# x turned on VectorE in 32x32 blocks instead of on TensorE, and TensorE's order of layers changed in five of nine units

**Profiler page.** The page is one execution under the profiler, slowest core; times in us unless marked ns, Lnnn a source line. Parts: engine busy times, 40 slices in busy tenths (PEclk is TensorE's granted clock), DMA queues, the critical chain, the costliest instruction groups (busy, mean ns, idle before and its releaser), DMA issues. The chain is left out here.

```text
span 255.6 us, 4240 instructions
## 1 busy us (share of the span) xinstructions
PE 215.9 (84%) x1786; PEld 145.3 (57%) x1786; DVE 138.2 (54%) x116; ACT 65.2 (26%) x149; POOL 159.2 (62%) x164
## 2 busy tenths in 40 slices
PE   0469999995869999999992999999449999998495
PEld 0347577753537666676671567576236657765274
DVE  2379999994963931950960079069103945312400
ACT  2502736624021133133131122312211131222111
POOL 4877778878777777777777777777777770000000
PEclk9958999998999999999999599999957999999957
DMA  5999999959379649929939900898920000000000
GB/s 179 266 362 367 425 327 269 395 222 252 91 195 389 133 113 354 247 60 316 290 65 352 252 9 9 226 324 242 295 36 9 7 7 4 0 3 0 3 0 0
DMA packets 20740, 45.34 MB, mean 177 GB/s; under 512 B 5770, under 2 KB 14195, under 8 KB 17395
## 3 DMA queue, kind: packets, MB, share of 16 engines
q1 hardware_dynamic: 15584, 43.76, 53.1%
q0 software_dynamic: 5120, 1.32, 4.3%
q10 hardware_dynamic: 18, 0.01, 0.0%
HBM read 39.80 MB, written 5.28 MB: 176 GB/s over the span
## 5 line engine op out<-in xcount | busy, mean ns | idle before, releaser
L304 POOL DMA_INDIRECT e_nat<-in_tbl_dram,ids x160 | 159.0, 994 | 51.4 <-issue 48.5
L487 DVE TENSOR_TENSOR prod<-x_odd,bank 128x2048 f32<-128x2048 f32 (+1 forms) x25 | 44.9, 1855 | 46.8 <-issue 37.7
L487 DVE TENSOR_TENSOR prod<-x_even,bank 128x2048 f32<-128x2048 f32 x20 | 44.3, 2281 | 45.4 <-issue 42.0
L596 PE MATMUL bank<-prod,c_all 128*32 128x256 f32 (+1 forms) x720 | 43.7, 359 | 5.7 <-DVE prod L487 5.7
L612 PE MATMUL bank<-z,late 128*128 128x256 f32 (+1 forms) x144 | 42.9, 428 | 0.0
L524 PE MATMUL bank<-late,small_parts 125*64 125x512 bf16 x216 | 33.1, 407 | 5.8 <-DVE late L466 5.4
L466 DVE TENSOR_SCALAR late<-x_odd,const 125x2048 bf16<-125x2048 f16 x54 | 36.3, 744 | 2.7 <-DMA x_odd<-idx 2.0
L596 PEld LDWEIGHTS bank<-prod,c_all 128*32 128x32 f32 x720 | 21.2, 109 | 22.1 <-DVE prod L487 9.3
L622 PE MATMUL bank<-h,late 128*128 128x256 f32 (+1 forms) x144 | 31.9, 379 | 0.0
L612 PEld LDWEIGHTS bank<-z,late 128*128 128x128 f32 x144 | 26.7, 219 | 6.5 <-issue 0.9
L524 PEld LDWEIGHTS bank<-late,small_parts 125*64 125x64 bf16 x216 | 19.6, 116 | 17.6 <-issue 7.2
(11 more groups left out here) (49 smaller groups left out, 138.4 us busy)
## 6 DMA issues: line engine op xcount, KB each, us to landing
x_even<-x_by_f SPq DMA_DIRECT2D x12, 1024.0 KB, 10.1
x_odd<-x_by_f SPq DMA_DIRECT2D x12, 1024.0 KB, 8.2
x_by_f<-x_t SPq DMA_DIRECT2D x8, 640.0 KB
x_nat<-in_r_x_dram SPq DMA_DIRECT2D x8, 624.0 KB, 6.9
x_odd<-idx SPq DMA_DIRECT2D x6, 512.0 KB, 6.9
e_nat<-in_tbl_dram,ids POOLq DMA_INDIRECT x160, 3.8
prod<-n_dense_and_weights_dram SPq DMA_DIRECT2D x1, 1536.0 KB, 17.0
prod<-in_sel_a_dram SPq DMA_DIRECT2D x1, 1280.0 KB, 11.6
```

What stands on the lines that cost most here:

```text
L304: nc.gpsimd.indirect_dma_start(e_nat[:, g, n * D:(n + 1) * D], None, T[f"tbl_{t}"], bass.IndirectOffsetOnAxis(ap=ids[:, g, t:t + 1], axis= ...
L487: nc.vector.tensor_tensor(piece[n % NPR][:, 0:HALF_H * wd].rearrange("p (h n) -> p h n", n=wd), x, e, ALU.mult).then_inc(prod_ready, 1)
L596: ins = nc.tensor.matmul(zp[32 * q:32 * q + 32, half * W:half * W + wd], c_all[:, k, pair, :], piece[n % NPR][:, pair * wd:(pair + 1) * wd ...
```

**Starting point.**

- measured time, median of 3: 255.01 us (253.54 to 256.29)
- profiled execution: 257.47 us; its span 255.6 us
- TensorE matmul busy (PE): 215.9 us, 84%
- TensorE weight load busy (PEld): 145.3 us, 57%
- VectorE busy (DVE): 138.2 us, 54%
- ScalarE busy (ACT): 65.2 us, 26%
- GpSimd busy (POOL): 159.2 us, 62%
- mean granted clock of TensorE: 0.927

**Reference program.**

```python
e = stack([tbl_t[ids[:, t]] for t in range(16)], axis=1)      # 2048 x 16 x 16; tables of 1000 to 125000 rows
# L0: xl = e (b, S=16, D=16), x0 = r_x0 (b, F=39, 16); w, alpha, hv are weights, K = 16
A  = repeat(x0, S, axis=1)                                     # b, S*F, H=16
Bm = repeat(e, F, axis=2).reshape(b, S * F, D)
z  = einsum('bnh,bnd,nk,khd,kd->bkh', A, Bm, alpha, w, hv)
h  = concatenate([z.reshape(b, 256), dense_ctx], axis=1)       # 2048 x 272
h  = maximum(h @ W_top1 + b_top1, 0)                           # 512
h  = maximum(h @ W_top2 + b_top2, 0)                           # 256
y  = h @ W_top3                                                # 2048 x 1
```

**Patch.** The transposes of x leave TensorE, and their copies leave ScalarE. VectorE transposes 32x32 blocks within its partitions instead, four instructions for each step, and x is loaded in another order of rows for it (row 2p+j on partition p). What it writes is stored to DRAM with four DMAs in place of one, each from 32 partitions, in runs of 64 elements (256 bytes) where a run had 256. VectorE does step 0 ahead of the one-hots, step 1 behind one-hot 12, step 2 and 3 behind unit 0, and step u+3 behind unit u. In units 4 to 6 both halves of the first layer of the unit before stand ahead of the transposes that wait for gathered rows; before, they stood behind them. In the last unit (8) the transposes and spreads of the second and third window stand earlier, and second and third layer are between contractions.

```diff
@@ -82,10 +82,12 @@
 
 
 
-X_AFTER = {-1: 0, 6: 1, 26: 2}
-X_AHEAD = len(X_AFTER)
+X1_AFTER = 12
+X_AHEAD = 3
+XB = 32
+X_BLOCKS, X_GROUPS = FPAD * H // XB, P // XB
+
 ALPHA_AFTER, C_AFTER = LAST_OF_PAIR[0], LAST_OF_PAIR[1]
-XPARTS = ("xa", "xb", "xc")
 
 
 UNITS = [(s, 0, W) for s in range(STEPS - 1)] + [(STEPS - 1, 0, P), (STEPS - 1, P, P)]
@@ -97,20 +99,25 @@
 assert set(E_WINDOWS[0][:4]) == set(LAST_GATHERS[0]) and all(c > 0 for c in meets([10, 11, 12, 7, 8])) and meets([14]) == [2]
 
 
+
+FIRST_LAYER_FIRST = (4, 5, 6)
+
+
 def uses_of(u):
     layers = [(name, u - 1) for name in ("a0", "a1", "b")] if u > 0 else []
     y = [("y", u - 1)] if u > 0 else []
     if u < LAST:
-        x = [(name, u + X_AHEAD) for name in XPARTS] if u + X_AHEAD < STEPS else []
-        return [("eT", u)] + layers + x + y
+        if u in FIRST_LAYER_FIRST:
+            return layers[:2] + [("eT", u)] + layers[2:] + y
+        return [("eT", u)] + layers + y
     if u == LAST:
-        return [("e0", u)] + layers + [("e1", u)] + y + [("e2", u)]
+        a0, a1, b = layers
+        return [("e0", u), a0, ("e1", u), a1, b, ("e2", u)] + y
     return layers + y
 
 
 
-PRO_USES = [(name, s) for s in range(X_AHEAD) for name in XPARTS]
-USES = PRO_USES + [use for u in range(LAST + 2) for use in uses_of(u)]
+USES = [use for u in range(LAST + 2) for use in uses_of(u)]
 
 
 def interaction_tower(nc, T, out):
@@ -152,7 +159,8 @@
         e_nat = sb("e_nat", [P, STEPS * SUB, NG])
         e_t = sb("e_t", [P, 3, W])
         x_nat = [sb(f"x_nat{u}", [P, SUB, FPAD * H]) for u in range(2)]
-        x_t = [sb(f"x_t{u}", [P, XT, W]) for u in range(2)]
+
+        x_t = [sb(f"x_t{u}", [P, X_BLOCKS, XB, SUB]) for u in range(2)]
         z = sb("z", [P, 2, W])
         h1 = sb("h1", [P, N1 // P, W])
         h2 = sb("h2", [P, N2 // P, W])
@@ -195,6 +203,7 @@
         const_in, vectors_in, small_in = sem("const_in"), sem("vectors_in"), sem("small_in")
         sel_o_in, sel_a_in, mlp_in = sem("sel_o_in"), sem("sel_a_in"), sem("mlp_in")
         x_nat_in = [sem(f"x_nat_in{u}") for u in range(2)]
+        x_turned = [sem(f"x_turned{u}") for u in range(2)]
         x_t_out = [sem(f"x_t_out{u}") for u in range(2)]
         x_in = [[sem(f"x{c}_in{u}") for u in range(2)] for c in range(3)]
         gathered = [sem(f"gathered{s}") for s in range(STEPS)]
@@ -228,19 +237,19 @@
         @block.sync
         def _(sp):
             ids_rows = T["ids"].rearrange("(g p) t -> p g t", p=P)
-            x_rows = T["r_x0"].rearrange("(s j p) f h -> s p j (f h)", p=P, j=SUB)
+            x_rows = T["r_x0"].rearrange("(s p j) f h -> s p j (f h)", p=P, j=SUB)
 
             def load_x_nat(s):
                 if s >= 2:
 
-                    k, before = scratch("xc", s - 2)
-                    sp.wait_ge(sc_full[k], before + 1)
+                    sp.wait_ge(x_turned[s % 2], 4 * (s // 2))
                 sp.dma_start(x_nat[s % 2][:, :, 0:F * H], x_rows[s]).then_inc(x_nat_in[s % 2], 16)
 
             def store_x_t(s):
-                k, before = scratch("xc", s)
-                sp.wait_ge(sc_free[k], before + 1)
-                sp.dma_start(x_dram[s].rearrange("(b r) n -> r b n", r=P), x_t[s % 2][:]).then_inc(x_t_out[s % 2], 16)
+                sp.wait_ge(x_turned[s % 2], 4 * (s // 2 + 1))
+                rows = x_dram[s].rearrange("(b r) (g n) -> g r b n", r=XB, g=X_GROUPS)
+                for g in range(X_GROUPS):
+                    sp.dma_start(rows[g], x_t[s % 2][XB * g:XB * g + XB].rearrange("p b i j -> p b (i j)")).then_inc(x_t_out[s % 2], 16)
 
             def load_x(c, s):
                 rows, times = (32, 4) if c < 2 else (16, 8)
@@ -266,14 +275,12 @@
             store_x_t(0)
             load_x_nat(2)
             sp.dma_start(dense_w, T["dense_and_weights"]).then_inc(dense_in, 16)
-            sp.wait_ge(x_t_out[0], 16)
+            sp.wait_ge(x_t_out[0], 16 * X_GROUPS)
             for c in range(3):
                 load_x(c, 0)
             store_x_t(1)
             load_x_nat(3)
-            store_x_t(2)
-            load_x_nat(4)
-            sp.wait_ge(x_t_out[1], 16)
+            sp.wait_ge(x_t_out[1], 16 * X_GROUPS)
             for c in range(3):
 
                 last = LAST_OF_PAIR[c]
@@ -284,11 +291,12 @@
             sp.wait_ge(oh_used[last % NOH], last // NOH + 1)
             sp.dma_start(w1, T["W_top1_z"]).then_inc(mlp_in, 16)
             sp.dma_start(w2, T["W_top2"].rearrange("(c p) n -> p c n", p=P)).then_inc(mlp_in, 16)
-            store_x_t(3)
-            load_x_nat(5)
+            for s in (2, 3):
+                store_x_t(s)
+                load_x_nat(s + 2)
             for s in range(2, STEPS):
 
-                sp.wait_ge(x_t_out[s % 2], 16 * (s // 2 + 1))
+                sp.wait_ge(x_t_out[s % 2], 16 * X_GROUPS * (s // 2 + 1))
                 for c in range(3):
                     sp.wait_ge(prod_ready, NPIECE * (s - 2) + min(2 * (c + 1), NPIECE))
                     load_x(c, s)
@@ -374,14 +382,7 @@
                 k, before = scratch(name, s)
                 src, free = sc[k], sc_free[k]
                 act.wait_ge(sc_full[k], before + 1)
-                if name in XPARTS:
-                    m = XPARTS.index(name)
-                    if m == 0 and s >= 2:
-
-                        act.wait_ge(x_t_out[s % 2], 16 * (s // 2))
-                    dst = x_t[s % 2][:, 2 * m:min(2 * m + 2, XT), :]
-                    nc.scalar.activation(dst, src[:, 0:W * dst.shape[1]].rearrange("p (b n) -> p b n", n=W), ACT.Copy).then_inc(free, 1)
-                elif name == "eT":
+                if name == "eT":
                     wd = UNITS[s][2]
                     nc.scalar.activation(e_t[0:E_ROWS[0], 0, 0:wd], src[0:E_ROWS[0], 0:wd], ACT.Copy).then_inc(et_ready, 1)
                     nc.scalar.activation(e_t[0:E_ROWS[1], 1, 0:wd], src[0:E_ROWS[1], W:W + wd], ACT.Copy).then_inc(free, 1)
@@ -405,16 +406,9 @@
                     act.wait_ge(free, before + 1)
                     act.dma_start(out[step * W + at:step * W + at + wd].rearrange("b o -> o b"), y[0:1, s % 2, 0:wd]).then_inc(y_out[s % 2], 16)
 
-            def empty_x(s):
-                for name in XPARTS:
-                    empty(name, s)
-
-            empty_x(0)
-            empty_x(1)
             copy_sel()
             keep(0)
             copy_al()
-            empty_x(2)
             cast_dense(0)
             keep(1)
             copy_c()
@@ -433,9 +427,22 @@
             nc.vector.memset(small_parts[:, :, 3, :], 0.0).then_inc(zeroed, 1)
             for u in range(2):
                 nc.vector.memset(x_nat[u][:, :, F * H:], 0.0).then_inc(zeroed, 1)
+            def transpose_x(s):
+                u = s % 2
+                dve.wait_ge(x_nat_in[u], 16 * (s // 2 + 1))
+                if s >= 2:
+
+                    dve.wait_ge(x_t_out[u], 16 * X_GROUPS * (s // 2))
+                for j in range(SUB):
+
+                    nc.vector.transpose(x_t[u][:, 0:16, :, j], x_nat[u][:, j, 0:4 * P].rearrange("p (c r a) -> p c a r", c=2, a=2)).then_inc(x_turned[u], 1)
+                    nc.vector.transpose(x_t[u][:, 16:, :, j], x_nat[u][:, j, 4 * P:].rearrange("p (r a) -> p a r", a=2)).then_inc(x_turned[u], 1)
+
             dve.wait_ge(idx_in, 16)
             nc.vector.tensor_copy(idx_flat16[:], idx_flat[:]).then_inc(idx_cast, 1)
             nc.vector.memset(c_all[:], 0.0).then_inc(zeroed, 1)
+            dve.wait_ge(zeroed, 3)
+            transpose_x(0)
             dve.wait_ge(small_hi, 1)
             nc.vector.tensor_tensor(small_rest[:], small[:], small_parts[:, :, 0, :], ALU.subtract).then_inc(small_left, 1)
             dve.wait_ge(small_mid, 1)
@@ -465,6 +472,8 @@
                 row = CHUNK0[t] + c
                 nc.vector.tensor_scalar(onehot[n % NOH][0:VP, :], idx[DENSE.index(t)][0:VP, :], vocab_row[0:VP, row:row + 1], None,
                                         ALU.is_equal).then_inc(oh_ready[n % NOH], 1)
+                if n == X1_AFTER:
+                    transpose_x(1)
                 if n == 20:
                     diagonal()
                 if n == 38:
@@ -486,6 +495,10 @@
                         e = e_rep[c][:, l * W:l * W + wd].rearrange("p (o n) -> p o n", o=1).to_broadcast([P, HALF_H, wd])
                         nc.vector.tensor_tensor(piece[n % NPR][:, 0:HALF_H * wd].rearrange("p (h n) -> p h n", n=wd), x, e,
                                                 ALU.mult).then_inc(prod_ready, 1)
+                if u == 0:
+                    transpose_x(2)
+                if u + X_AHEAD < STEPS:
+                    transpose_x(u + X_AHEAD)
 
         @block.tensor
         def _(pe):
@@ -498,20 +511,6 @@
             def emptied(name, s):
                 k, before = scratch(name, s)
                 pe.wait_ge(sc_free[k], before + 1)
-
-            def transpose_x(s):
-                pe.wait_ge(x_nat_in[s % 2], 16 * (s // 2 + 1))
-                for m, name in enumerate(XPARTS):
```

(43 more changed lines are left out.)

**Outcome.** Change in run time: -4.7%.

| | before | changed |
|---|---|---|
| time, median | 256.09 us (6 runs; 3 of them stand ahead of the prediction) | 244.25 us (6 runs) |
| ratio | | 0.9533, 95% interval 0.9451 to 0.9614 |
| span of the profiled execution | 255.6 us | 243.8 us |
| mean granted clock of TensorE | 0.927 | 0.979 |

The kernel is 4.7% faster. The ratios in this document are taken over the executions that lie within 1.5% of the fastest one of the same kernel, so that a ratio can differ a little from that of the two medians.

What follows compares the result with a forecast made beforehand. The prediction took GpSimd's gathers to bound the kernel, the end being set by unit 6's landing and the work behind it. Sum: 255.0 - 5.3 - 3.1 + 1.0 = 247.6 us, range 243.5 to 252.5.

Steps and rivals of the forecast that it cites:

- What bounds the kernel: From unit 4 on: GpSimd's 160 gathers hold the kernel, the last out at about 210 us; unit 6's landing sets the end.
- Taking the transposes of x off TensorE gives nothing: Ahead of unit 6's landing: all transposes of x stand there, so taking them away only lengthens the waits.
- The prologue grew: Start of the kernel: may grow by a few us, which the waits of units 4 to 6 absorb.
- First layer ahead of the wait, 5.3 us: Unit 6: first layer runs inside the wait for gathered rows; unit ends near 204 instead of 209.45, 5.3 us less.
- Last unit, 3.1 us: Unit 8, first transpose to end of last contraction: 17.4 us becomes 14.2 with the spreads drawn ahead, 3.1 us less.
- What follows is unchanged: Tail behind the last unit's last contraction: claimed to stay as before, with no gain in the sum.
- A later landing, 1.0 us: Gathers: VectorE's transposes may hold GpSimd up and 256-byte stores go out among the gathers' packets; 1 us lost.
- the strongest way to a slower kernel: Every unit: small stores delay x and gathers, 2 us a step over seven steps, ending near 261 us; slower 0.06.

**Why the prediction was right, and where its terms were off.**

The forecast was 247.6 us (243.5 to 252.5), faster; it became 244.25, 0.75 us above the lower end of the range, with a term of 3.7 us missing from the sum: that the range held was luck in part. The main cause of the gain is TensorE's order of work at two places, around the wait for unit 6's gathered rows and in the last unit, and the clock that this order keeps. With only the order changed, and x still transposed on TensorE, the kernel took 246.24 us, 0.9612 of before (0.9526 to 0.9698), and its span was 243.6 us beside the changed kernel's 243.8. With only x moved to VectorE it took 0.9957 (0.9914 to 1.0).

- **What bounds the kernel: right.** The prediction said that the gathers set when unit 6 may start, and that only what stands behind this counts. GpSimd's 160 gathers took 159.0 us busy before and 158.5 after, and unit 6 began at 188.62 and 190.22 us. It holds less tightly for the changed kernel: of the wait for these rows 0.88 us were left, and in two other executions with the new order TensorE found the rows there, at 188.60 and 192.02 us.
- **Taking the transposes of x off TensorE gives nothing: right for that change by itself.** The freed time went into waits: with x moved and the order left, TensorE waited 15.8 us for gathered rows instead of 11.8. The prologue grew, as the prediction allowed: TensorE first waited 16.1 us for VectorE, and came to unit 0 at 61.78 us instead of 59.78. VectorE's 32 transposes took 15.3 us busy, where the prediction had estimated 12.
- **First layer ahead of the wait, 5.3 us: right in size.** Unit 6 took 15.60 us instead of 20.83, 5.2 less. Putting that layer back behind the wait made unit 6 20.65 us again and the kernel 250.54 us. Part of it is clock: after a wait of 6.63 us the clock was at 0.50 until 194.5, while in the run with x alone moved the wait was 1.82 us, the clock stayed at 1.00 and the same old order took 18.12. So about 2.5 us (18.12 - 15.60) belong to the order by itself and 2.7 to the clock, each from one execution. That the clock stayed whole in the changed kernel's unit 6 was luck in part: in two other executions with the same order of this unit the clock was at 0.50 in it for some 3 us, behind gaps of 0.85 to 1.03 us, and it took 17.45 and 17.49 us.
- **Last unit, 3.1 us: mis-sized.** It became 4.45 (17.31 to 12.86; the prediction had read the 17.31 as 17.4). Of 4.8 us of gaps 1.0 is left, since the spread of the third window and the third layer of the unit before now fill the time in which VectorE makes the last products.
- **"What follows is unchanged": wrong, and the largest miss, 3.7 us.** The tail holds the same instructions but went from 13.46 to 9.74 us, because it no longer runs at half clock (two float32 products took 1.22 us, now 0.71). The prediction read the gaps of the last unit as idle time only. They also brought the clock to 0.50, from 2.4 to 1.2 GHz, for the work behind them, from about 242.4 to 252.6 us. The run that kept the old order but filled its gaps with useless products had a clock of 1.00 and a tail of 9.7 us, where the unfilled one had 0.50 and 12.2; unit and tail together were 3.9 us shorter with more work in them. This agrees with the Trainium skill, "TensorE: Matmul & The Clock Gate", part 1, which has the activity of the array release a throttle of its clock, and with "Perfetto Trace Analysis", section Matmul Optimizations, which asks for matmuls back to back.
- **A later landing, 1.0 us: unit 6 began 1.6 us later in the profile, its cause not shown.** The prediction blamed VectorE's transposes and the stores in 256-byte runs. GpSimd was not held up (its last gather began at 209.3 us, before at 209.9). As to the stores, the median time of a gather to its landing was 4.7 us after and 3.8 before, but 2.4 in two other runs with the small stores, and 5.0 with the large ones. It differs from execution to execution by more than the term, as the start of unit 6 does (188.60 to 192.02 us with the small stores).

The sum of the profiled parts is 5.2 + 4.5 + 3.7 - 1.6 = 11.8 us. The prediction had 5.3 + 3.1 + 0 - 1.0 = 7.4 (it wrote 247.6 for 255.0).

What stays open is how much x on VectorE is worth once the order is changed. With x on TensorE and the new order TensorE came to unit 6 only after its rows, so it had no room left there. The four spans of that kernel were 243.6 to 244.7 us, and five of the changed kernel 240.1 to 243.8, which points to 2 to 3 us for x on VectorE. But the two ratios to the kernel before (0.9612 and 0.9533) have intervals that overlap, and the two kernels were not run side by side.

**What to carry to other kernels.**

Find the last wait that is set from outside, and count only what stands behind it: taking work from an engine ahead of it buys waiting, and putting work that is ready into the wait buys as much of it as delayed the chain behind the wait. Here 5.5 us of first layer moved, and 2.5 us were gained at whole clock, since its second half had run beside VectorE's products. Short gaps on TensorE can cost twice, once as idle time and once as a lower clock for what follows, so when a change closes gaps, look at the granted clock behind them, and price the next stage at the whole clock if it stood at half.

**What the runs showed of the hardware.**

The clock's second price was not expected: gaps of 0.2 to 1.4 us, 4.8 us in all over a unit of 17.3, were followed by some 10 us at a clock of 0.50. Where it falls is not fixed by the program. With the same old order of the last unit it fell 12.3 us behind the unit's start in one execution, 14.6 in another, and only when the unit had ended, 17.5 us behind its start, in the kernel before. And in the new order of unit 6, with nearly the same gaps, it fell in two executions and stayed at 1.00 in two.

The small stores cost little. The main queue moved the same 43.76 MB in 15584 packets before and in 31328 after:

```profile
q1 hardware_dynamic: 31328, 43.76, 58.9%
```

Its share of 16 engines' span went from 53.1% of 255.6 us to 58.9% of 243.8 us, that is from 2172 to 2298 us of engine time: 126 us for 15744 packets, 8 ns on average for each that was added, or 1 us a step over 16 engines. The prediction had named 2 us a step as the strongest way to a slower kernel. The Trainium skill, "DMA: Bandwidth & Descriptors", section Why small descriptors are slow (HBM only), has a fixed overhead of about three cycles for each packet. That the same bytes in more packets took more engine time agrees with it; whether the 8 ns are that overhead no run here shows.

VectorE's transpose took 685 ns for 128x512 float32 with strided operands, and 268 ns for 128x128; the four of a step take 1.9 us.
